# Expert-aligned down weights by way of DRAM in four transfers, in place of 352 transfers inside SBUF

### What is the reference?

```python
x = x + xattn(layernorm(x), ctx, ctx, mask, Wq, bq, Wk, bk, Wv, bv, Wo, bo)   # 16 heads of 8
# the feed-forward part, on y = layernorm(x), as 4096 rows
scores = sigmoid(y @ gate_w.T)             # best 4 of 8 groups, best 8 experts of those, weights scaled by 2.5
expert_out[e] = (silu(y @ Wg[e].T) * (y @ Wu[e].T)) @ Wd[e].T
x = x + sum_e rw[:, e] * expert_out[e] + (silu(y @ Sg.T) * (y @ Su.T)) @ Sd.T
```

### Which lines change?

The down weights go from `w_hi` and `w_lo` to two tensors in DRAM in one transfer each, issued as soon as all weights are split. After attention one transfer each brings them back in the order by expert. For this the rows of the down weights are laid out by block and then by set of 16 experts on the host, and the dense down products take their block from its new place.

```diff
+        wm_hi, wm_lo = (nc.dram_tensor(f"down_weights_{k}", (128, RR * D), F16, kind="Internal").ap() for k in ("high", "low"))
...
             sp.wait_ge(s_wsplit, NP)
+            for dst, src in ((wm_hi, w_hi), (wm_lo, w_lo)):
+                sp.dma_start(dst, src[:, 2 * WC:2 * WC + RR * D]).then_inc(s_wm, 16)
             sp.wait_ge(s_pv, NC * CB)
             sp.wait_ge(s_xb, NC)
-            for dst, src in ((wd_hi[:, :], w_hi), (wd_lo, w_lo)):
-                to = dst.rearrange("p (q x d) -> p q x d", q=NS, x=SE)
-                down_rows = src[:, 2 * WC:2 * WC + RR * D].rearrange("p (q m d) -> p q m d", q=NS, m=SB)
-                for x_ in range(SE):
-                    for m_ in range(SB):
-                        sp.dma_start(to[m_:m_ + SB * (SR - 1) + 1:SB, :, x_, :],
-                                     down_rows[SR * x_:SR * x_ + SR, :, m_, :]).then_inc(s_wd, 16)
+            sp.wait_ge(s_wm, 32)
+            for dst, src in ((wd_hi[0:EI, :], wm_hi), (wd_lo[0:EI, :], wm_lo)):
+                rows_ = src.rearrange("p (m c) -> (p m) c", m=SB).rearrange("(x h) (q d) -> h q x d", h=EI, d=D)
+                sp.dma_start(dst.rearrange("h (q x d) -> h q x d", q=NS, x=SE), rows_).then_inc(s_wd, 16)
...
+            def down_place(block):
+                return block if block >= RR else block % SB * NS + block // SB
+
             def down(n, block, start=False, stop=False):
                 wait_low(pe, n)
-                split_product(bank(6), bass.ds(2 * WC + block * 128, 128), h_hi[:, n % 2, :], h_lo[:, n % 2, :],
+                split_product(bank(6), bass.ds(2 * WC + down_place(block) * 128, 128), h_hi[:, n % 2, :], h_lo[:, n % 2, :],
                               start, stop).then_inc(s_d, 1)
...
                 if g == 0:
-                    pe.wait_ge(s_wd, 16 * 2 * SE * SB)
+                    pe.wait_ge(s_wd, 32)
...
+    rows_d[:RR * 128] = rows_d[:RR * 128].reshape(NS, SB, 128, D).transpose(1, 0, 2, 3).reshape(RR * 128, D)
```

More of the change, by code:

```diff
@@ L272, in build @@
         s_scat = [sem(f"rows_scattered_{k}") for k in range(8)]
-        s_wd = sem("down_weights_moved")
+        s_wm, s_wd = sem("down_weights_in_memory"), sem("down_weights_moved")
         s_xl = [sem(f"slot_rows_loaded_{k}") for k in range(XB)]
```

### What does the profiler show before the change?

How to read it: one execution, slowest core, us unless ns; L and a number is a source line. 1 busy time by engine, 2 the same in 40 slices (tenths; PEclk the granted TensorE clock), 3 DMA queues, 4 the chain that set the end, 5 groups by cost and what they waited for, 6 DMA issues and landing times.

```text
span 1074.5 us, 23777 instructions
## 1 busy us (share of the span) xinstructions
PE 845.3 (79%) x8125; PEld 527.8 (49%) x8125; DVE 693.3 (65%) x1400; ACT 548.1 (51%) x1022; POOL 598.9 (56%) x690
## 2 busy tenths in 40 slices
PE   5989889888889878999300077788889999999997
PEld 2565555555545443544200077777765444444453
DVE  2447676677676799977100057663357888888887
ACT  3555455555544554554200045555556666666664
POOL 6154564665647577777300034444448778788762
PEclk9989899899888999999755589999999999999998
DMA  4071643625101122222100179889941111111110
GB/s 139 13 206 50 174 126 98 181 79 149 50 9 42 35 61 59 61 54 59 19 11 11 22 165 194 198 195 200 199 116 37 36 52 37 38 45 45 45 27 20
DMA packets 179747, 90.16 MB, mean 84 GB/s; under 512 B 89216, under 2 KB 174400, under 8 KB 179648
## 3 DMA queue, kind: packets, MB, share of 16 engines
q1 hardware_dynamic: 171456, 72.08, 28.3%
q0 software_dynamic: 8192, 16.79, 5.5%
HBM read 25.12 MB, written 44.04 MB: 64 GB/s over the span
## 4 chain that ended last, share of the span: by engine, by line
PE 41%; SPq 23%; issue 9%; POOL 7%; DVE 7%; DMA 7%; ACT 5%; POOLq 0%; ACTq 0%; DVEq 0%
SPq L459 22%; DMA xrow<-slot_rows_in 6%; PE ps L1479 6%; PE ps L1660 5%; PE ps L1662 5%; PE ps L1661 5%; POOL k_st L664 3%; PE ps L1722 2%; PE ps L1458 2%; PE ps L1432 2%; PE ps L1723 2%; PE ps L1724 2%; PE ps L1465 1%; PE ps L1398 1%; PE ps L1386 1%
## 5 line engine op out<-in xcount | busy, mean ns | idle before, releaser
L889 ACT ACTIVATE v_z<-ps 128x512 f32<-128x512 f32 (+1 forms) x256 | 152.6, 596 | 286.0 <-PE ps L1724 169.0
L664 POOL TENSOR_TENSOR k_st<-w_in,q_st 128x512 f16<-128x512 f32 (+1 forms) x140 | 162.2, 1159 | 243.9 <-ACT q_st L895 216.6
L895 ACT ACTIVATE q_st<-w_in 128x512 f16<-128x512 f32 (+1 forms) x256 | 159.7, 624 | 47.1 <-DVE w_in L1231 42.5
L1216 DVE TENSOR_TENSOR w_in<-v_z,ps 88x512 f32<-88x512 f32 (+1 forms) x80 | 54.7, 684 | 190.2 <-PE ps L1724 172.4
L1722 PE MATMUL ps<-xrow,w_hi 128*88 128x256 f16 x256 | 71.7, 280 | 128.5 <-DMA xrow<-slot_rows_in 110.7
L608 POOL DMA_INDIRECT slot_rows_in<-xrow,idx x128 | 132.4, 1035 | 37.6 <-issue 37.1
L1209 DVE TENSOR_TENSOR v_z<-v_z,ps 128x512 f32<-128x512 f32 x176 | 120.4, 684 | 45.7 <-PE ps L1662 38.7
L1660 PE MATMUL ps<-x2t_hi,w_hi 128*128 128x512 f16 x384 | 146.6, 382 | 0.3 <-DVE w_in L1216 0.3
L1661 PE MATMUL ps<-x2t_lo,w_hi 128*128 128x512 f16 x384 | 146.5, 382 | 0.0
L1662 PE MATMUL ps<-x2t_hi,w_lo 128*128 128x512 f16 x384 | 146.3, 381 | 0.0
L675 POOL DMA_INDIRECT stage<-slot_rows_out,idx x128 | 128.3, 1002 | 31.3 <-issue 27.0
(11 more groups left out here) (204 smaller groups left out, 1785.2 us busy)
## 6 DMA issues: line engine op xcount, KB each, us to landing
slot_rows_in<-zeros SPq DMA_DIRECT2D x16, 1024.0 KB, 8.9
w_in<-w_all_dram SPq DMA_DIRECT2D x48, 184.0 KB, 3.3
slot_rows_out<-x2tf SPq DMA_DIRECT2D x16, 256.0 KB, 3.3
slot_rows_out<-xn SPq DMA_DIRECT2D x16, 256.0 KB, 2.5
slot_rows_out<-o_t SPq DMA_DIRECT2D x16, 256.0 KB, 2.6
slot_rows_out<-v_st SPq DMA_DIRECT2D x16, 256.0 KB, 3.3
stage<-w_hi SPq DMA_DIRECT2D x176, 8.0 KB
p_s<-w_lo SPq DMA_DIRECT2D x176, 8.0 KB
```

The source lines that it names most:

```text
L664: g.tensor_tensor(h_lo[at[0], at[1], :], h_f[at[0], at[1], :], h_hi[at[0], at[1], :], ALU.subtract).then_inc(s_hl, 1)
L889: a.activation(sg[rows, k, :], bank(k)[rows, :], ACT.Silu).then_inc(s_sg, 1)
L895: a.activation(h_hi[rows, k, :], h_f[rows, k, :], ACT.Copy).then_inc(s_hh, 1)
```

### What were the times without the change?

| | before |
|---|---|
| median of 3 runs | 1070.3 us (1068.52 to 1077.26) |
| the profiled execution's own time / span | 1076.28 us / 1074.5 us |
| TensorE busy, share of span | 845.3 us, 79% |
| VectorE / ScalarE / GpSimd busy | 65% / 51% / 56% |
| TensorE, tenths by slice (26.9 us each) | `5989889888889878999300077788889999999997` |
| granted clock, tenths by slice | `9989899899888899999999755589999999999998` |
| DMA engines, tenths by slice | `4071643625101122222100179889941111111110` |
| DMA moved | 90.16 MB in 179747 packets |

### What happened to the run time?

Change in run time: -9.4%.

| | before | after |
|---|---|---|
| median | 1069.41 us (4 runs, 1062.94 to 1077.26) | 968.88 us (4 runs, 965.65 to 973.83) |
| ratio to before | | 0.9061, 95% interval 0.8989 to 0.9134 |
| profiled execution's own time / span | 1076.28 / 1074.5 us | 973.83 / 972.0 us |

The page after: busy time, the 40 slices (24.3 us each now) and the chain by engine.

What follows compares the result with a forecast made beforehand. The prediction took transfer issue on the sync engine's queue, 23% of the chain of waits, to bound the kernel where the change acts. Starting the group loads 100 us earlier gave 1070.3 - 100 = 970 us, range 961 to 984 us.

Steps and rivals of the forecast that it cites:

- What bounds: Sync engine's queue: issuing 352 moves, 0.73 us apart from 358.2 to 614.7 us, holds 23% of the chain of waits.
- The new start of the group loads: Sync queue: first group load starts once the last scatter has landed, about 516 us, 100 us earlier than 616.1.
- The end of TensorE's wait: TensorE before its slot rows: earlier items end at about 520 us, so its 99.9 us wait all but vanishes.
- The gain: TensorE's wait for slot rows: 97 to 100 us of the 99.9 go; everything behind moves forward by the same amount.
- The dense products at other addresses: Dense products: they read as many weights as before at other addresses and should cost the same.
- The reads back: DMA engines after attention: 11264 runs of 256 bytes take an estimated 49 us, from near 358 to near 410 us.
- Reads of over 258 us, the way to no gain: Reads back from DRAM: over 258 us instead of 49, down weights after 616 us, kernel at about 1075 us.
- The scatters beside the reads: DMA engines after attention: scatters share them with the reads back, which may cost the scatters a few us.

### Why was the prediction right?

The main cause: the kernel before spent 257 us (358.2 to about 615 us) on issuing 352 small transfers from one queue, ahead of the loads that the sparse stage needs, and TensorE stood idle for 97.8 us until the first slot rows came. The change puts two stores (during attention) and two reads in their place. Median 1069.4 to 968.9 us, ratio 0.906.

- What bounds. The prediction held the issue on the sync engine's queue, and not the moving of data, for the limit. Shown: with the weights read from DRAM but still in 352 transfers the kernel took 1057.5 us, while 32 transfers with the same 11264 pieces took 970.0 us. From 510 to 614 us, while the queue still issued, the DMA engines of the kernel before were 9% busy. The Trainium skill, "DMA: Bandwidth & Descriptors", section "Issuing engines are not separate DMA queues", calls the time to initiate a transfer usually small beside the transfer itself. This trace shows the other case: 684 ns for each issue of 8 KB, one after the other, beside DMA engines that were 9% busy.
- The new start of the group loads. Forecast near 516 us, set by the last scatter (a store of rows to DRAM by GpSimd); measured 511.2 us, with the last scatter issued at 508.9 us. Of the 5 us, 3.6 are an attention that ended earlier in this execution, and about 1 lies in the last scatter: the load started 2.3 us after its issue, where about 3.4 were assumed. With half the moves, left inside SBUF, the load came 157.7 us after the end of attention, with 32 reads 157.0 and in the changed kernel 156.6. The scatter chain is the floor for this load.
- The end of TensorE's wait. Forecast: TensorE ends its earlier items at about 520 us, so that the wait all but vanishes. Measured: it ends them at 522.1 us in the kernel before and at 518.2 us in the changed one, some 164 us after attention in both, and then takes the first slot rows without any idle time. So TensorE's own earlier items now set the start of its sparse stage, and a first load a few us earlier would not have started it sooner.
- The gain. Forecast 97 to 100 us, the whole of TensorE's wait in that stretch. Its waits for slot rows fell by 97.1 us over the kernel (110.7 to 13.6), and the medians differ by 100.5 us. In the two traces the span fell by 102.5 us: 3.6 us in attention, where executions differ anyway, 101.3 us between the first move or read and the first load, and 2.4 us given back behind it, where TensorE takes the first rows 7.0 us after their load starts instead of 3.8, being busy with earlier items. That 970 us and 968.9 us agree to about 1 us is partly luck, as the four runs of the changed kernel spread over 8 us (965.65 to 973.83).
- The dense products at other addresses. Forecast without effect; the order of the rows and blocks alone measured 1069.6 us against 1070.5.
- The reads back. The estimate was 49 us, taken from a store of zeros in pieces of 512 bytes at the same price for each piece. It was too high by about 19 us: the DMA engines are busy with the reads for about 30 us. The miss cost the forecast nothing, as the first use of these weights comes 139 us later. Reads of over 258 us, the way to no gain that the prediction named, were nowhere near.
- The scatters beside the reads. Some us were allowed for. The slowest scatter took 11.4 us to land instead of 2.9, but GpSimd waited only three times, 1.5 us in all, and the last scatter was issued 154.3 us after the first read, as it was 154.4 us after the first move before.
- Said only in part: the moved down weights arrived as late as the loads. The prediction named their arrival after 616 us only as a danger of slow reads, and its sum takes the loads for the one thing to advance. With four group loads put ahead of the last 136 moves the kernel still took 1063.6 us, TensorE standing for 95.5 us up to the last move. The forecast held because the change advances both.

### What carries over to other kernels?

Where a queue issues many small transfers, multiply their number by the issue time in the trace and look at what is queued behind them in program order. The sign is DMA engines at a tenth of their time or less beside an idle TensorE while the queue keeps issuing (here 9% from 510 to 614 us). Aim only at the next thing that must be waited for: here half the moves, or 32 transfers, gave as much as two reads. The Trainium skill, "DMA: Bandwidth & Descriptors", section "Rules for kernel authors", advises to coalesce many small transfers into a large one; these traces agree, 352 issues of 8 KB taking 257 us and two of 1408 KB 13 us. When two things arrive late together, advance both: putting only the loads ahead of part of the moves took 1063.6 us for 1070.5, a ratio of 0.996 (0.992 to 1.000).

### What did the runs show that was not expected?

- The price of an issue depends on the form of the transfer, and not simply on its pieces of 256 bytes: in the trace 0.655 us for 32 pieces from DRAM, 0.684 us for 32 inside SBUF, 0.81 us for 44 inside SBUF from one partition, 0.80 us for 352 from DRAM. Of the two reads of 5632 pieces in the changed kernel the first issue took 1.04 us and the one right behind it 12.1 us. What sets these was not tried.
- The same 11264 pieces took about 30 us from the first issue on in two reads and in 32. In two the DMA engines show 83% busy over it (354 to 385 us), in 32 only 48% (350 to 383 us), so here the busy share is no measure of what was moved.
